# Another order of TensorE's projections and ScalarE's small steps between the units of a selective scan

## The chip, the cores and the metric

The kernel runs on one core of one Trainium2 chip. The metric is the time on the device in microseconds (us), the median of several runs. A core has TensorE (PE in the profile; its weight loads are PEld), VectorE (DVE), ScalarE (ACT), GpSimd (POOL) and SyncE (SP, which issues most of the DMAs). Each works through its own instructions in order and waits on semaphores.

## The reference

A batch of 32 images and texts goes through a patch embedding, one bidirectional selective scan layer and one mixture of experts. Cut to what matters:

```python
h = concat(embed(x), txt)                    # 32 x 274 x 192
n = layernorm(h)
x_conv, z = split(n @ in_proj_w.T)           # 384 channels each
u = silu(conv3(x_conv) + conv_b)
for k in (0, 1):                             # forwards and backwards in time
    dt_in, Bp, Cp = split(u_k @ xw_k.T)      # 48, 16, 16
    delta = softplus(dt_in @ dtw_k.T + dtb_k)
    for t: h_t = h_t-1 * exp(delta_t * A) + delta_t * u_t * B_t    # 16 states
           y_t = sum over states of h_t * C_t, + u_t * D
h = h + ((y_0 + y_1) * z) @ out_proj_w.T
h = h + experts(layernorm(h))                # 8 experts, the best one by a router
```

## The kernel before

The 384 channels are three blocks (J = 3) of 128 partitions, with 274 positions each: 822 columns. A batch element i is a loop body of 32 units u: 16 states of the forward direction (k = 0) and 16 of the backward one (k = 1). A unit is:

- ScalarE, `exps`: da_ps = exp(delta * a_neg), three instructions, into one of two PSUM buffers (`u % 2`).
- GpSimd, `times_b`: dbu_s = du * B, two units in one instruction, four units ahead.
- VectorE, `scan`: the scan over time of da_ps and dbu_s.
- the product with C: on VectorE (`times_c`, into hc, a ring of four) for 22 units, on GpSimd (into hp, a ring of two) for the ten with `u % 16` in 1, 4, 7, 10, 13.
- TensorE, `add`: adds hc or hp to y_ps by identity matmuls, one unit later for VectorE's products, three units later for GpSimd's.

`gate` on VectorE multiplies the finished y_ps by z_s, right after unit 0 of the next element. The expert stage follows after the last element.

The rest of the layer, for neighbouring elements, is put between these units by a list that is written out by hand, `USES`: (unit, kind, j, k). At that unit TensorE runs `put` ahead of its sums, into one of two PSUM banks of misc in turn, and at the next unit ScalarE copies it out with `take`, behind the exponentials of the unit after that:

- e (patch embedding, two) and t (transposes of the normalized h into hx, two) for element i + 2
- x (convolution and projection, three), dt and bc (the step and B, C inputs, from u_s), p (the delta projection, three for each direction k) for element i + 1
- z (three) for element i itself, from the hx of i
- o (output projection and residual, three) for element i - 1
- s (transposes of the second norm's output, two) and l (router logits) for element i - 2

A bank is reused by the second use after it, so `put` waits until the use before last has been copied:

```python
if not (isinstance(count, int) and count < 2):
    pe.wait_ge(misc_free, count - 1)
```

ScalarE's step u is: exponentials of unit u + 1, then `take` of the uses at unit u - 1, then a step of the sigmoid (`SG_AT`, four steps, for silu of x), of softplus (`SOFT_AT`: two steps for each direction), operations of the second layer norm of element i - 1 (`LN2_AT`, 12 operations) and of the first layer norm of element i + 2 (`LN_AT`, 13 operations), each a range of operations for a unit. `take` of p makes two copies (Abs into absx, Relu into relx); softplus works on absx.

GpSimd makes u_s (`times_sigmoid`) at unit `SILU_AT` and delta and du (`delta_du`) at units `DELTA0_AT` and `DELTA1_AT`. SP's queue loads the next patches once e 1 is done, stores h0 once the first norm's second operation is done, stores B and C once bc is copied and loads them back, broadcast to 128 partitions; it waits in order.

Of the kernel before, what the change touches and what calls it, by code (L numbers as in the profile page):

```python
# [5 lines left out]
def early_fusion_kernel(nc: bass.Bass, patches, txt, convT, conv_bias, cls, pos, inT, dw_rows, dw_b, xpT, dtT, dt_b,  # L6
# [35 lines left out]
    with top:  # L42
# [6 lines left out]
        def ps(stack, name, shape):  # L49
# [222 lines left out]

        USES = [(1, "x", 0, 0), (2, "x", 1, 0), (3, "x", 2, 0), (7, "o", 0, 0), (7, "o", 1, 0), (9, "e", 0, 0),
# [4 lines left out]

        def nth(kind, j):

            return [(u[1], u[2], u[3]) for u in USES].index((kind, j, 0))

        X_LAST, O_LAST, S_LAST, E_LAST = nth("x", 2), nth("o", 2), nth("s", 1), nth("e", 1)
        BC, Z_LAST, T_LAST = nth("bc", 0), nth("z", 2), nth("t", 1)
        AHEAD_OF = {"s": -2, "l": -2, "o": -1, "z": 0, "x": 1, "dt": 1, "bc": 1, "p": 1, "e": 2, "t": 2}
        SG_AT, SILU_AT, GATE_AT, DELTA0_AT, DELTA1_AT = (5, 6, 8, 10), 11, 0, 24, 0
        SOFT_AT = {20: (0, 0), 21: (0, 1), 30: (1, 0), 31: (1, 1)}
        LN_AT = {13: (0, 3), 14: (3, 4), 15: (4, 6), 16: (6, 7), 18: (7, 11), 24: (11, 13)}  # L290
        LN_OPS = 13
        LN2_AT = {14: (0, 1), 16: (1, 2), 22: (2, 3), 23: (3, 5), 26: (5, 6), 27: (6, 7), 29: (7, 8), 31: (8, 12)}
        LN2_OPS = 12

        def first_uses(b):
            return [u[1:] for u in USES if u[1] in ("e", "t")] if b is not None else []

        NO = 3
        FRONT = [u[1:] for u in USES if AHEAD_OF[u[1]] == 1]
        BEFORE = [(0, u) for u in first_uses(0)] + [(0, u) for u in FRONT] + [(1, u) for u in first_uses(1)]  # L300
# [4 lines left out]
        def active(i, kind):  # L305

            return 0 <= i + AHEAD_OF[kind] < B

        def number(i, n):

            if not isinstance(i, int):
                return number(2, 0) - 2 * len(USES) + len(USES) * i + n
            held = sum(active(b, u[1]) for b in range(i) for u in USES)
            return len(BEFORE) + held + sum(active(i, u[1]) for u in USES[:n] if i < B)

# [19 lines left out]
        def has(i, kind):  # L335
            return not isinstance(i, int) or active(i, kind)
# [289 lines left out]
        def _(act):  # L626
# [82 lines left out]
            def norm2(b, p, a, z, o_last):  # L709

                c = LN2_OPS * b
                mean, rstd, shift = lst2[:, 1, :], lst2[:, 4, :], lst2[:, 5, :]
                for op in range(a, z):
                    if op == 0:
                        act.wait_ge(misc_free, o_last + 1)
                        act.activation(mean, lst2[:, 0, :], ACT.Copy, scale=-1.0 / D).then_inc(ln2, 1)
                    elif op < 4:
                        t = op - 1
                        act.wait_ge(ln2, c + 1)
                        act.activation(junk[0:ROWS[t], t, :], xh[p][0:ROWS[t], t, D:2 * D], ACT.Square,  # L720
                                       bias=mean[0:ROWS[t], t:t + 1], accum_out=lst2[0:ROWS[t], 2, t:t + 1]).then_inc(ln2, 1)
                    elif op == 4:
                        act.wait_ge(ln2, c + 4)
                        act.activation(lst2[:, 3, :], lst2[:, 2, :], ACT.Ln, scale=1.0 / D, bias=c_eps[:, :]).then_inc(ln2, 1)
                    elif op == 5:
                        act.wait_ge(ln2, c + 5)
                        act.activation(rstd, lst2[:, 3, :], ACT.Exp, scale=-0.5).then_inc(ln2, 1)
                    elif op < 9:
                        t = op - 6
                        act.wait_ge(ln2, c + 6)  # L730
                        act.activation(shift[:, t:t + 1], mean[:, t:t + 1], ACT.Copy, scale=rstd[:, t:t + 1]).then_inc(ln2, 1)
                    else:
                        t = op - 9
                        act.wait_ge(ln2, c + 9)
                        act.activation(xh[p][0:ROWS[t], t, 0:D], xh[p][0:ROWS[t], t, D:2 * D], ACT.Identity,
                                       scale=rstd[0:ROWS[t], t:t + 1], bias=shift[0:ROWS[t], t:t + 1]).then_inc(ln2, 1)

            def soft(nxt, k, step):

                c = 4 * (2 * nxt + k)  # L740
                if step == 0:
                    act.wait_ge(sp_exp, c + 3)
                    act.activation(absx[:, :, :], absx[:, :, :], ACT.Exp, scale=-1.0).then_inc(sp_exp, 1)
                else:
                    act.wait_ge(sp_exp, c + 4)
                    act.activation(absx[:, :, :], absx[:, :, :], ACT.Ln, bias=1.0).then_inc(sp_ln, 1)  # L746

            def sigmoid(b, step, x_last):

                c = 3 * b  # L750
                if step == 0:
                    act.wait_ge(misc_free, x_last + 1)
                    act.activation(absx[:, :, :], relx[:, :, :], ACT.Relu, bias=c_sat[:, :]).then_inc(sg_exp, 1)
                elif step == 1:
                    act.wait_ge(sg_exp, c + 1)
                    act.activation(absx[:, :, :], absx[:, :, :], ACT.Exp, scale=-1.0, bias=c_sat[:, :]).then_inc(sg_exp, 1)
                elif step == 2:
                    act.wait_ge(sg_exp, c + 2)
                    act.activation(absx[:, :, :], absx[:, :, :], ACT.Ln, bias=1.0).then_inc(sg_exp, 1)
                else:  # L760
                    act.wait_ge(sg_exp, c + 3)
                    act.activation(absx[:, :, :], absx[:, :, :], ACT.Exp, scale=-1.0).then_inc(sg_ok, 1)
# [17 lines left out]
            def body(i, p, g):  # L780
                for u in range(UN):
# [5 lines left out]
                    if u in SG_AT and has(i, "x"):  # L787
                        sigmoid(i + 1, SG_AT.index(u), number(i, X_LAST))
                    if u in SOFT_AT and has(i, "x"):
                        soft(i + 1, *SOFT_AT[u])  # L790
                    if u in LN2_AT and has(i, "o"):
                        norm2(i - 1, 1 - p, *LN2_AT[u], number(i, O_LAST))
                    if u in LN_AT and has(i, "e"):
                        norm1(i + 2, *LN_AT[u], number(i, E_LAST))

# [504 lines left out]
```

## Time and profile before

| | |
|---|---|
| time, median of 3 runs | 3237.0 us (3236.95 to 3238.73) |
| profiled execution, its own time | 3235.09 us |
| span of the profiled execution, first to last instruction | 3233.3 us |
| mean granted clock of TensorE | 0.944 |
| instructions | 43945 |

The profile is of one execution. Times in its rows are microseconds from the span's start. A row of the timeline has start, length, engine, line of the kernel, operation, what is written and read, and in brackets the idle time before it and what ended that. Instructions of one engine overlap by some 0.1 us at their ends, so the time that a row takes from its engine is the distance to the next row's start. Clock shares are of 2.4 GHz: 0.50 is 1.2 GHz.

### The profile page before, as it was taken

How to read it: one execution, taken by the hardware profiler on the slowest of the kernel's cores; microseconds unless marked ns; L12 is line 12 of the kernel's file. 1: busy time of each engine (PE TensorE's matmuls, PEld its weight loads, DVE VectorE, ACT ScalarE, POOL GpSimd, SP SyncE). 2: the span in 40 equal slices, each digit the busy share in tenths (PEclk: the TensorE clock that was granted, in tenths of full speed). 3: DMA queues.
4: the chain of work that ended last, by engine and by line, in shares of the span. 5: the costliest groups of instructions: out<-in, count | busy, mean ns of one | idle time of the engine just before them, and what ended most of it. 6: DMA issues, size and time to landing. Idle time of an engine off the chain costs nothing.

```text
span 3233.3 us, 43945 instructions
## 1 busy us (share of the span) xinstructions
PE 2959.5 (92%) x11164; PEld 1851.9 (57%) x11164; DVE 2757.9 (85%) x2074; ACT 2302.6 (71%) x5804; POOL 2762.6 (85%) x1184
## 2 busy tenths in 40 slices
PE   5899999999999999999999999999999997389998
PEld 4555555565566556555555555555555554256665
DVE  1999999999999999999999999999999999733232
ACT  4778878777777777787777787777787776434443
POOL 3999999999999999999999999999999998433433
PEclk7999999999999999999999999999999999689999
DMA  5333333333333333333333333333333322312221
GB/s 163 115 126 132 132 131 121 124 122 131 130 130 109 123 123 121 127 131 131 129 130 125 131 131 128 123 124 118 128 131 132 124 106 103 76 50 62 61 62 49
DMA packets 72410, 375.30 MB, mean 116 GB/s; under 512 B 17739, under 2 KB 42885, under 8 KB 55493
## 3 DMA queue, kind: packets, MB, share of 16 engines
q1 hardware_dynamic: 63748, 351.30, 31.2%
q0 software_dynamic: 8512, 22.46, 2.4%
q14 instruction: 111, 0.90, 0.1%
q8 instruction: 39, 0.64, 0.1%
HBM read 343.01 MB, written 30.71 MB: 116 GB/s over the span
## 4 chain that ended last, share of the span: by engine, by line
PE 37%; DVE 33%; issue 14%; ACT 12%; POOL 2%; DVEq 1%; DMA 0%; ACTq 0%; SPq 0%; POOLq 0%
DVE da_ps L1115 21%; PE y_ps L958 10%; PE misc L899 7%; ACT da_ps L776 6%; DVE dbu_s L1115 6%; PE up_ps L1039 4%; DVE hc L1126 4%; PE y_ps L953 4%; PE dn_ps L1064 3%; PE up_ps L1045 3%; POOL dbu_s L546 1%; PE misc L911 1%; PE misc L928 1%; PE y_ps L970 1%; PE at_ps L1055 1%
## 5 line engine op out<-in xcount | busy, mean ns | idle before, releaser
L546 POOL TENSOR_TENSOR dbu_s<-rows_bc,du 128x1644 f32<-128x1644 f32 x512 | 1727.1, 3387 | 35.0 <-POOL hp L558 26.7
L776 ACT ACTIVATE da_ps<-delta,a_neg 128x274 f32<-128x274 f32 x3072 | 1340.9, 479 | 401.0 <-DVE hc L1126 316.1
L1115 DVE TENSOR_TENSOR_SCAN da_ps<-da_ps,dbu_s 128x825 f32<-128x825 f32 x704 | 1313.7, 1866 | 61.2 <-ACT da_ps L776 61.1
L958 PE MATMUL y_ps<-hc,ident 128*128 128x512 f32 (+1 forms) x2816 | 1163.4, 544 | 66.1 <-DVE hc L1126 66.0
L958 PEld LDWEIGHTS y_ps<-hc,ident 128*128 128x128 f32 x2816 | 534.1, 199 | 561.5 <-issue 415.5
L1126 DVE TENSOR_TENSOR hc<-da_ps,rows_bc 128x822 f32<-128x822 f32 x704 | 714.7, 1015 | 75.0 <-PE y_ps L958 2.8
L1115 DVE TENSOR_TENSOR_SCAN dbu_s<-da_ps,dbu_s 128x825 f32<-128x825 f32 x320 | 597.2, 1866 | 12.8 <-ACT da_ps L776 12.8
L558 POOL TENSOR_TENSOR hp<-dbu_s,rows_bc 128x822 f32<-128x822 f32 x320 | 569.8, 1781 | 35.8 <-DVE dbu_s L1115 35.7
L953 PE MATMUL y_ps<-hp,ident 128*128 128x512 f32 (+1 forms) x1280 | 504.6, 516 | 0.0
L953 PEld LDWEIGHTS y_ps<-hp,ident 128*128 128x128 f32 x1280 | 249.8, 195 | 209.6 <-issue 166.3
L899 PE MATMUL misc<-hx,inT 96*128 96x274 f32 x1152 | 281.6, 399 | 2.1 <-DVE diag_d L1095 1.5
L606 POOL DMA_INDIRECT out<-o_s,idx_u x76 | 75.0, 987 | 212.4 <-DVE o_s L1230 208.1
L899 PEld LDWEIGHTS misc<-hx,inT 96*128 96x128 f32 x1152 | 221.9, 193 | 55.3 <-issue 1.8
L1221 DVE TENSOR_TENSOR act_s<-g,up_ps 128x512 f32<-128x512 f32 x76 | 52.3, 688 | 207.8 <-ACT g L857 207.8
L857 ACT ACTIVATE g<-up_ps 128x512 f32<-128x512 f32 x76 | 45.4, 598 | 209.3 <-PE up_ps L1045 209.3
L928 PE MATMUL misc<-dt_in,dtT_s 48*128 48x274 f32 x384 | 151.5, 477 | 43.3 <-ACT relx L671 40.0
L516 POOL TENSOR_TENSOR delta<-relx,absx 128x822 f32<-128x822 f32 x64 | 123.6, 1931 | 47.4 <-ACT absx L746 47.3
L670 ACT ACTIVATE absx<-misc,dtb 128x274 f32<-128x274 f32 x192 | 91.3, 476 | 91.9 <-PE misc L928 89.7
L884 PE MATMUL misc<-convT_s,xt 128*99 128x192 f32 (+1 forms) x768 | 139.2, 332 | 9.0 <-DVE posb L1081 9.0
L1039 PE MATMUL up_ps<-rows_bc,xsT 128*128 x304 | 144.7, 599 | 0.3 <-issue 0.3
L884 PEld LDWEIGHTS misc<-convT_s,xt 128*99 128x99 f32 (+1 forms) x768 | 127.8, 169 | 20.6 <-DMA emb_bias<-in_conv_bias 9.0
L928 PEld LDWEIGHTS misc<-dt_in,dtT_s 48*128 48x128 f32 x384 | 61.0, 199 | 134.1 <-issue 59.5
(154 smaller groups left out, 3047.4 us busy)
## 6 DMA issues: line engine op xcount, KB each, us to landing
rows_bc<-bc_rows SPq DMA_DIRECT2D x128, 2192.0 KB, 8.9
xt<-in_patches SPq DMA_DIRECT2D x32, 591.0 KB, 3.8
h<-h_s SPq DMA_DIRECT2D x32, 222.8 KB
xh<-h SPq DMA_DIRECT2D x32, 222.8 KB
rows<-xh SPq DMA_DIRECT2D x32, 148.5 KB
rows<-xh SPq DMA_DIRECT2D x32, 147.0 KB
rows_bc<-in_w_head SPq DMA_DIRECT2D x1, 4096.0 KB, 12.1
rows<-xh SPq DMA_DIRECT2D x32, 115.5 KB
```

The costliest lines, as they stand in the source:

```text
L516: gp.tensor_tensor(delta[:, k, :, :], relx[:, :, :], absx[:, :, :], ALU.add).then_inc(delta_ok, 1)
L546: gp.tensor_tensor(dbu_s[:, s:s + 2, :, 1:LP], b_all[k][:, n:n + 2, :].unsqueeze(2).to_broadcast([128, 2, J, L]), du[:, k, :, :].unsqueeze ...
L558: gp.tensor_tensor(hp[:, m % RINGP, :].rearrange("p (j t) -> p j t", j=J), dbu_s[:, u % SLOTS, :, 1:LP], c_all[k][:, n:n + 1, :].to_broadc ...
L776: e = act.activation(da_ps[:, u % 2, LP * j + 1:LP * j + LP], delta[:, k, j, :], ACT.Exp, scale=a_neg[:, J * k + j, n:n + 1])
L884: mm = pe.matmul(m[0:ROWS[j], 0:D], xt[:, c, OFF[j]:OFF[j] + ROWS[j]], convT_s[:, c, :], start=(c == 0), stop=False)
L899: mm = pe.matmul(m[:, 0:L], inT3[:, h, w, 128 * j:128 * j + 128], hx[p][:, h, w:w + L], start=(h == 0 and w == 0), stop=(h == 1 and w == 2))
L928: mm = pe.matmul(m[:, 0:L], dtT_s[r, 128 * j:128 * j + 128], dt_in[r, :], start=True, stop=True)
L953: mm = pe.matmul(y_ps[:, a:b], ident[:, :], hp[:, pool_units(0, u) % RINGP, a:b], start=False, stop=last)
L958: mm = pe.matmul(y_ps[:, a:b], ident[:, :], hc[:, (dve_units(0, u) + 2 * ND * p) % RING, a:b], start=False, stop=last)
L1039: pe.matmul(up_ps[:, t % 2, n, :], xsT[t % 2][:, n, :], wh_s[:, n, bass.ds(e, 1), :].rearrange("p o h -> p (o h)"), start=True, stop=False)
L1115: dve.tensor_tensor_scan(o, a, b, 0.0, ALU.mult, ALU.add).then_inc(scan_ok, 1)
L1126: dve.tensor_tensor(hc[:, (m + 2 * ND * p) % RING, :].rearrange("p (j t) -> p j t", j=J), h, c_all[k][:, n:n + 1, :].to_broadcast([128, J, ...
```

## The change

Only the tables of the hand-written order change: at which unit of the loop body TensorE and ScalarE do each of the small steps. The instructions are the same ones, in the same number and sizes.

TensorE's uses, before to after: x 2 from unit 3 to 4; o from 7, 7, 13 to 4, 7, 7; e from 9, 10 to 12, 13; s from 12, 22 to 20, 20; z from 18, 22, 24 to 21, 21, 26; p of k = 0 from 16, 18, 19 to 16, 17, 18; p of k = 1 from 24, 26, 28 to 23, 24, 25; t from 24, 25 to 27, 29; l from 25 to 28. x 0, x 1, dt and bc stay. Where several uses share a unit, their order in the list holds.

ScalarE's steps: the sigmoid, the first layer norm and the second layer norm at other units; softplus of k = 1 one unit earlier. GpSimd's u_s at unit 13 in place of 11.

```diff
-        USES = [(1, "x", 0, 0), (2, "x", 1, 0), (3, "x", 2, 0), (7, "o", 0, 0), (7, "o", 1, 0), (9, "e", 0, 0),
-                (10, "e", 1, 0), (12, "s", 0, 0), (13, "o", 2, 0), (15, "dt", 0, 0), (16, "bc", 0, 0),
-                (16, "p", 0, 0), (18, "p", 1, 0), (18, "z", 0, 0), (19, "p", 2, 0), (22, "s", 1, 0), (22, "z", 1, 0),
-                (24, "z", 2, 0), (24, "p", 0, 1), (24, "t", 0, 0), (25, "l", 0, 0), (25, "t", 1, 0), (26, "p", 1, 1),
-                (28, "p", 2, 1)]
+        USES = [(1, "x", 0, 0), (2, "x", 1, 0), (4, "x", 2, 0), (4, "o", 0, 0), (7, "o", 1, 0), (7, "o", 2, 0),
+                (12, "e", 0, 0), (13, "e", 1, 0), (15, "dt", 0, 0), (16, "bc", 0, 0), (16, "p", 0, 0),
+                (17, "p", 1, 0), (18, "p", 2, 0), (20, "s", 0, 0), (20, "s", 1, 0), (21, "z", 0, 0), (21, "z", 1, 0),
+                (23, "p", 0, 1), (24, "p", 1, 1), (25, "p", 2, 1), (26, "z", 2, 0), (27, "t", 0, 0), (28, "l", 0, 0),
+                (29, "t", 1, 0)]
...
-        SG_AT, SILU_AT, GATE_AT, DELTA0_AT, DELTA1_AT = (5, 6, 8, 10), 11, 0, 24, 0
-        SOFT_AT = {20: (0, 0), 21: (0, 1), 30: (1, 0), 31: (1, 1)}
-        LN_AT = {13: (0, 3), 14: (3, 4), 15: (4, 6), 16: (6, 7), 18: (7, 11), 24: (11, 13)}
+        SG_AT, SILU_AT, GATE_AT, DELTA0_AT, DELTA1_AT = (6, 9, 10, 11), 13, 0, 24, 0
+        SOFT_AT = {20: (0, 0), 21: (0, 1), 29: (1, 0), 30: (1, 1)}
+        LN_AT = {4: (0, 1), 14: (1, 4), 15: (4, 6), 20: (6, 7), 23: (7, 10), 24: (10, 11), 26: (11, 13)}
         LN_OPS = 13
-        LN2_AT = {14: (0, 1), 16: (1, 2), 22: (2, 3), 23: (3, 5), 26: (5, 6), 27: (6, 7), 29: (7, 8), 31: (8, 12)}
+        LN2_AT = {10: (0, 2), 11: (2, 3), 12: (3, 5), 14: (5, 6), 17: (6, 8), 22: (8, 9), 24: (9, 10), 29: (10, 11), 30: (11, 12)}
```

## Rows read from the trace of the kernel before

**Rows 1.** The page: busy us (share of the span) and instructions by engine.

```profile
PE 2959.5 (92%) x11164; PEld 1851.9 (57%) x11164; DVE 2757.9 (85%) x2074; ACT 2302.6 (71%) x5804; POOL 2762.6 (85%) x1184
```

**Rows 2.** Waits of VectorE from 160 to 2700 us: total us, times, longest.

```profile
DVE da_ps L1115 <- ACT da_ps L776: 12.9, 16, 1.2
DVE dbu_s L1115 <- ACT da_ps L776: 12.8, 16, 1.0
DVE yg L1103 <- PE y_ps L953: 9.2, 30, 0.3
DVE hc L1126 <- PE y_ps L958: 2.8, 13, 0.5
```

**Rows 3.** The gate's line in three stretches: count, ns, first and last start.

```profile
L1103 DVE TENSOR_TENSOR yg<-y_ps,z_s x30: 1014/1015/1017, 240.1 to 2676.8; 128x822 f32<-128x822 f32 x30
...
L1103 DVE TENSOR_TENSOR yg<-y_ps,z_s x2: 1014/1015/1016, 1836.2 to 1919.2; 128x822 f32<-128x822 f32 x2
...
L1103 DVE TENSOR_TENSOR yg<-y_ps,z_s x2: 1015/1016/1016, 1666.5 to 1751.3; 128x822 f32<-128x822 f32 x2
```

**Rows 4.** Timeline of VectorE: scans of units 1, 2, 3 and 29, element 19.

```profile
1667.46 1.87 DVE L1115 TENSOR_TENSOR_SCAN dbu_s<-da_ps,dbu_s 128x825 f32<-128x825 f32 x1
1669.24 1.86 DVE L1115 TENSOR_TENSOR_SCAN da_ps<-da_ps,dbu_s 128x825 f32<-128x825 f32 x1
...
1672.14 1.87 DVE L1115 TENSOR_TENSOR_SCAN da_ps<-da_ps,dbu_s 128x825 f32<-128x825 f32 x1
...
1739.67 1.88 DVE L1115 TENSOR_TENSOR_SCAN dbu_s<-da_ps,dbu_s 128x825 f32<-128x825 f32 x1 [0.97 <-ACT da_ps L776]
```

**Rows 5.** Timeline of TensorE at units 24 to 26 of the same element.

```profile
1725.08 1.54 PE L953 MATMUL y_ps<-hp,ident 128*128 128x512 f32 x4
1726.46 1.09 PE L915 MATMUL misc<-hx,inT_z 96*128 96x274 f32 x4
1727.48 0.73 PE L928 MATMUL misc<-dt_in,dtT_s 48*128 48x274 f32 x2
1730.03 0.44 PE L892 MATMUL misc<-ident,xn 99*96 99x99 f32 x3 [1.83 <-ACT z_s L657]
1730.70 2.02 PE L911 MATMUL misc<-rw_s,x2T 96*99 96x8 f32 x12 [0.23 <-ACT relx L671]
1732.58 0.67 PE L892 MATMUL misc<-ident,xn 99*96 99x99 f32 x3
1733.04 3.03 PE L958 MATMUL y_ps<-hc,ident 128*128 128x512 f32 x4
```

**Rows 6.** Windows: busy us (instructions) by engine, then TensorE's granted clock.

```profile
1727.10:1730.50 3.40, 1.55 (x7) 0.57 (x6) 3.20 (x3) 3.40 (x9) 3.40 (x2) 1.00 0.07 17
1730.50:1740.70 10.20, 10.00 (x26) 5.78 (x27) 9.02 (x7) 7.01 (x20) 9.98 (x5) 0.50 0.33 126
...
1153.60:1164.00 10.40, 7.87 (x26) 4.31 (x25) 9.78 (x8) 8.82 (x20) 10.32 (x6) 1.00 0.24 94
```

**Rows 7.** Timeline of ScalarE at steps 24, 25 and 27 of element 19.

```profile
1727.40 0.97 ACT L706 ACTIVATE xn<-h_s,lst 98x192 f32<-98x192 f32 x2
1728.28 1.30 ACT L776 ACTIVATE da_ps<-delta,a_neg 128x274 f32<-128x274 f32 x3
1729.53 0.38 ACT L657 ACTIVATE z_s<-misc 128x274 f32<-128x274 f32 x1
...
1737.32 0.49 ACT L670 ACTIVATE absx<-misc,dtb 128x274 f32<-128x274 f32 x1 [2.34 <-PE misc L928]
...
1738.08 0.29 ACT L731 ACTIVATE lst<-lst 99x1 f32<-99x1 f32 x1
```

**Rows 8.** Timeline of TensorE at the end of element 12: sums of units 30, 31.

```profile
1156.55 1.65 PE L958 MATMUL y_ps<-hc,ident 128*128 128x512 f32 x4 [1.27 <-DVE hc L1126]
1159.46 1.65 PE L958 MATMUL y_ps<-hc,ident 128*128 128x512 f32 x4 [1.26 <-DVE hc L1126]
```

**Rows 9.** Timeline of GpSimd at unit 11 of element 19: u_s.

```profile
1692.93 1.93 POOL L529 TENSOR_TENSOR u_s<-relx,absx 128x822 f32<-128x822 f32 x1 [0.69 <-ACT absx L762]
```

## The prediction, made before the change was timed

> **What bounds the kernel now.** I read the shares by engine first. They name no bound: TensorE is at 92%, VectorE and GpSimd both at 85% [rows 1], and all three are held back by the prologue and by the expert stage at the end. So I went to the loop over the batch and asked which engine waits least there. From 160 to 2700 us VectorE's waits come to 12.9 + 12.8 + 9.2 + 2.8 = 37.7 us of 2540, that is 1.5% [rows 2]. VectorE sets the pace of the loop, and nothing that another engine saves can be worth more than these 37.7 us.
>
> The gate product runs once per batch element, so its starts give the length of one. Over 29 of them it is (2676.8 - 240.1) / 29 = 84.02 us. One of the shortest is 1919.2 - 1836.2 = 83.0 us, and the one that starts at 1666.5 takes 84.8 us [rows 3]. The short one is VectorE's own work: a unit whose state product is GpSimd's lasts 1669.24 - 1667.46 = 1.78 us, one whose product is VectorE's lasts 1672.14 - 1669.24 = 2.90 us [rows 4]. Ten and 22 of them and the gate (1.02 us and its wait) make 17.8 + 63.8 + 1.3 = 82.9 us. The excess over that is (84.02 - 83.0) x 29 = 30 us in the loop. This is what can be won.
>
> Who takes it? VectorE waits for ScalarE's exponentials 16 + 16 times, 25.7 us in all, and 13 times for TensorE to free a ring buffer, 2.8 us [rows 2]: some 16 elements with two waits each, (12.9 + 12.8) / 16 = 1.6 us an element. One such wait is that of 0.97 us before the scan of unit 29 at 1739.67 [rows 4]. Read it backwards. ScalarE was late with these exponentials because it had stood 2.34 us before absx of p (1, 1), for TensorE [rows 7]. TensorE came late to that p, at twice the usual time per matmul: the state sums at 1733.04 need some 3 us for four matmuls against 1.38 us at 1725.08 [rows 5]. The granted clock says why: it is 1.00 (2.4 GHz) from 1727.1 to 1730.5 and 0.50 (1.2 GHz) from 1730.5 to 1740.7 [rows 6]. And what did TensorE do before it fell? From the end of p at 1728.2 to the next state sum at 1733.04 it ran two small transposes and the twelve 8-column matmuls of the logits, with a gap of 1.83 us: 4.8 us with next to no columns [rows 5]. That gap is a bank's: t 0 is the second use after z 2, of the same bank of misc, and starts at 1730.03, right after ScalarE's copy of z 2 (1729.53, 0.38 us) [rows 5, 7].
>
> So the chain is: z 2, p, t 0, l and t 1 stand together at units 24 and 25; TensorE runs thin there; its clock falls; two p's are still to come, at units 26 and 28; ScalarE waits for them in order, ahead of the exponentials; VectorE waits.
>
> **The Trainium skill** (TensorE: Matmul & The Clock Gate, Terms) prices time at a reduced clock by the share of pulses lost: half of 10.2 us is 5.1 us, and sixteen times that 82 us, an estimate by the page. VectorE's rows show 1.6 us each and 25.7 us in all, since TensorE is not the engine that ends last; the sum below goes by the rows.
>
> **The change, part by part.** No instruction is added or removed, none gets another size. What moves:
>
> *The second delta's p (units 24, 26, 28 to 23, 24, 25), z 2 (24 to 26), t (24, 25 to 27, 29), l (25 to 28).* I work it out from the start of unit 26's scan as zero; units 27 to 31 and the next 0 then start at 1.78, 4.68, 7.58, 9.36, 12.26 and 15.16 [rows 4]. ScalarE in step 26: three exponentials of 1.25 us together, p (2, 1) 0.76, the two last layer norm operations 0.88 [rows 7]: done at 0.1 + 1.25 + 0.76 + 0.88 = 3.0. The exponentials of unit 28 follow, to 4.3, and are due at 4.68: on time by 0.4 us. This is the tightest step that I find on ScalarE (step 17, with bc, p and two small norm operations, leaves 0.6). z 2's copy follows, to 4.65. TensorE: z 2 waits for the copy of p (1, 1) in step 25, about -0.6, and takes 1.0; the sums of units 25 and 23, 1.38 each, last to 3.3 [rows 5]; t 0 finds its norm done at 3.0 and runs to 3.75; l waits for z 2's copy until 4.75 and takes 0.94 (half of the 1.88 at half clock) to 1.88, I take 1.0 [rows 5]: 5.8. Then the sum of unit 27, t 1, the sums of 28 and 26. The stretch without a sum shrinks from 4.8 to 5.8 - 3.3 = 2.5 us. And behind it nothing on ScalarE waits for a long job: l's copy comes in step 29, from 7.6 + 1.4 = 9.0 on, t 1's in step 30; both have 3 us in hand. All six p's are over by then; none is late even if the clock falls here. The two waits of 1.6 us per element have no cause left.
>
> *s 0 and s 1 (12, 22 to 20), z 0 and z 1 (18, 22 to 21).* s and z now use the two banks in turn, so that z 0 waits for s 0's copy, which stands in step 21 behind the exponentials: about 1.3 us of gap on TensorE, beside four state sums before and after it, 1.38 us each. The sums have a ring of four buffers behind VectorE, so a gap of 1.3 us reaches nobody. Zero; without that cover 1.3 us.
>
> *o (7, 7, 13 to 4, 7, 7), x 2 (3 to 4), e (9, 10 to 12, 13).* Their copies are short and none of them is followed at once by a unit of 1.78 us with more work than fits. Zero. SP's loads of the next patches and the store of h0 move some three units later with e 1 and the second norm operation; both are wanted half an element later. The residual loads and the load of B and C are not moved on SP; GpSimd's instructions are the same.
>
> *The sigmoid (5, 6, 8, 10 to 6, 9, 10, 11) and u_s (11 to 13).* On GpSimd u_s goes behind one hp product and one dbu_s of 3.38 us. Before, it started at 1692.93, 0.95 us into unit 11 (1667.46 plus four units of 1.78 and six of 2.90) [rows 4, 9]. Now it ends about 0.1 + 1.74 + 3.38 + 1.93 = 7.1 us after the start of unit 11, 1.3 us into unit 13. Its first user is dt at unit 15, ahead of which TensorE has the sums of units 12 and 10, not before 2.9 us into unit 13. It is in time by 1.6 us.
>
> *Softplus of the second delta (30, 31 to 29, 30), the norms.* GpSimd gets the second delta a unit earlier; it is not the bound. Zero.
>
> **The sum.** The profiled execution took 3235.1 us, 1.9 below the median of 3237.0 us. Less 30 us of excess: 3205; by the waits alone, 25.7 + 2.8 = 28.5, it is 3207. I take 29 us and leave 2 us for small waits that the new order may make: profiled 3206 + 2 = 3208, and with the 1.9 us 3210 for the median. The prologue and the expert stage are the same. The gate's 9.2 us stays: it waits for the last sums of the element, whose order is unchanged.
>
> **The rivals.**
>
> *The clock falls all the same, later, and slower is the result.* Place: t 0, l and t 1 at units 27 to 29. For it speaks that 2.5 us are still thin. The Trainium skill (TensorE: Matmul & The Clock Gate, HAM oscillation) has a rule against such orders: idle stretches between bursts send the clock back to half, each time. Against it speaks that two gaps of 1.27 and 1.26 us with one sum between them leave the clock at 1.00 [rows 6, 8]. Price: from 5.8 to 15.2 TensorE has 6.0 us of work (four sums, a transpose) before the element's end; at half speed for 10.2 us it takes 12, 2.6 us too long, and the gate waits for it. It decides from 30 / 2.6 = 12 elements of 29 on; in 16 of them it costs 42 us and the time is 3237 + 11 = 3248. A fall of a third of that length costs 1.7 us, and the wait for unit 30's product, 12.3 - 10.5 = 1.8 us, swallows it.
>
> *Part of it only.* The fall comes in part of the elements, or ScalarE's 0.4 us of slack in step 26 isn't there: half of the gain, 3222.
>
> *The change does not do what it says: a new wait for the old one.* u_s comes after TensorE has reached dt; the thin stretch then lies at unit 15, ahead of three p's, the same train as now. 1.6 us in as many elements: 3237. Against it the 1.6 us worked out above.
>
> **How the numbers follow.** 0.62 for the forecast, 3210, with 3203 (all of the 30 us and a little of the edge) to 3216. 0.12 for part of it (3216 to 3229), 0.12 for the new wait (within 6 us of 3237), 0.14 for the clock at the edge (3248, up to 3280 if every element pays). 3203 to 3230 leaves out the last two and the least of the others, some 2 in 10 and a little more. 0.2% is 6.5 us, about what a measurement of this kernel can tell from no change: faster 0.74, same 0.12, slower 0.14.
>
> **What would show it.** Right: gates 83.0 us apart throughout; VectorE's waits for ScalarE in the loop from 25.7 us to under 4; no wait of ScalarE before absx of p above 1 us; VectorE's share of the loop at 99%; no granted clock of 0.50 for 10 us between units 23 and 26. Wrong: waits of the gate for TensorE well above 9.2 us (clock at the edge), TensorE waiting for u_s before dt, or scans waiting for ScalarE at units 28 or 29.

## The result, and the profile after

The changed kernel takes 3204.4 us (median of 4 runs, 3203.33 to 3205.73). The kernel before took 3236.97 beside it (3230.79 to 3238.73). The ratio is 0.9903, with a 95% interval of 0.9886 to 0.992: 1% faster. The profiled execution of after took 3203.33 us, of which the span is 3201.5.

The page of after, span and busy line, against [rows 1]:

```profile
span 3201.5 us, 43945 instructions
...
PE 2897.8 (91%) x11164; PEld 1807.1 (56%) x11164; DVE 2754.8 (86%) x2074; ACT 2299.8 (72%) x5804; POOL 2760.7 (86%) x1184
```

The instructions are the same ones. TensorE's busy time falls by 61.7 us with no matmul less: it runs at half clock more seldom. VectorE's busy time falls by 3.1 us; why is told with the bound below.

Waits of VectorE in after from 160 to 2700 us (total us, times, longest), against [rows 2]:

```profile
DVE yg L1103 <- PE y_ps L953: 9.1, 30, 0.3
DVE hc L1126 <- DVE da_ps L1115: 2.8, 13, 0.5
```

Both waits for ScalarE's exponentials are gone. The gate's wait is what it was. So are the 13 waits before hc; only the releaser's name has changed, to VectorE's own scan.

The gate's line in after over the loop, against the first of [rows 3]:

```profile
L1103 DVE TENSOR_TENSOR yg<-y_ps,z_s x30: 1014/1015/1016, 238.2 to 2646.0; 128x822 f32<-128x822 f32 x30
```

An element now lasts (2646.0 - 238.2) / 29 = 83.03 us, against 84.02. Over 29 elements that is 28.9 us. The profiled executions differ by 3235.09 - 3203.33 = 31.8. The first gate comes 1.9 us earlier (240.1 to 238.2), and from the last gate to the end of the span it takes 555.5 us against 556.5.

The place of the old chain, TensorE's timeline in after (start, length, then idle time and releaser in brackets), against [rows 5]; first dt and z 2, then the thin stretch of element 19, then that of element 20:

```profile
1685.96 1.55 PE L924 MATMUL misc<-u_s,xpT_s 128*112 128x274 f32 x6
...
1713.83 1.19 PE L915 MATMUL misc<-hx,inT_z 96*128 96x274 f32 x4 [0.48 <-ACT relx L671]
...
1717.63 0.44 PE L892 MATMUL misc<-ident,xn 99*96 99x99 f32 x3
1719.14 1.14 PE L911 MATMUL misc<-rw_s,x2T 96*99 96x8 f32 x12 [1.08 <-ACT z_s L657]
1720.13 1.63 PE L958 MATMUL y_ps<-hc,ident 128*128 128x512 f32 x4
...
1726.87 1.65 PE L958 MATMUL y_ps<-hc,ident 128*128 128x512 f32 x4 [1.64 <-DVE hc L1126]
...
1803.20 2.68 PE L958 MATMUL y_ps<-hc,ident 128*128 128x512 f32 x4
...
1809.94 1.65 PE L958 MATMUL y_ps<-hc,ident 128*128 128x512 f32 x4 [0.38 <-DVE hc L1126]
```

Windows of after (busy us by engine, then the granted clock), against [rows 6]:

```profile
1717.60:1720.20 2.60, 1.52 (x17) 1.32 (x16) 2.50 (x3) 2.43 (x7) 2.60 (x2) 1.00 0.07 23
1720.20:1730.40 10.20, 7.11 (x23) 3.44 (x22) 9.89 (x8) 7.93 (x19) 10.20 (x5) 1.00 0.56 222
...
1803.60:1807.00 3.40, 3.40 (x8) 1.75 (x7) 3.30 (x4) 2.13 (x7) 3.40 (x2) 0.50 0.91 294
```

t 0 and l stand alone from 1717.63 to 1720.13, 2.5 us, where 4.8 us stood before. In element 19 the clock stays at 1.00 through and behind this stretch. In element 20 the same stretch is followed by 3.4 us at 0.50 from 1803.6 on, and the sum at 1803.20 takes 2.68 us for 1.63. Such a fall of 3.4 us, at units 28 and 29, stands in 12 elements of the loop. None stands at units 23 to 26, and none lasts 10 us. No VectorE wait goes with them.

ScalarE's timeline in after, step 26 of element 19, against [rows 7]:

```profile
1714.59 1.32 ACT L776 ACTIVATE da_ps<-delta,a_neg 128x274 f32<-128x274 f32 x3 [0.81 <-DVE hc L1126]
1715.84 0.47 ACT L670 ACTIVATE absx<-misc,dtb 128x274 f32<-128x274 f32 x1
...
1717.46 1.31 ACT L776 ACTIVATE da_ps<-delta,a_neg 128x274 f32<-128x274 f32 x3
1718.70 0.38 ACT L657 ACTIVATE z_s<-misc 128x274 f32<-128x274 f32 x1
```

VectorE's timeline in after, scans of units 11, 13, 26 and 28 of element 19:

```profile
1675.43 1.86 DVE L1115 TENSOR_TENSOR_SCAN da_ps<-da_ps,dbu_s 128x825 f32<-128x825 f32 x1
...
1681.23 1.87 DVE L1115 TENSOR_TENSOR_SCAN dbu_s<-da_ps,dbu_s 128x825 f32<-128x825 f32 x1
...
1714.47 1.87 DVE L1115 TENSOR_TENSOR_SCAN dbu_s<-da_ps,dbu_s 128x825 f32<-128x825 f32 x1
...
1719.14 1.87 DVE L1115 TENSOR_TENSOR_SCAN da_ps<-da_ps,dbu_s 128x825 f32<-128x825 f32 x1
```

absx of p (2, 1) starts with no wait where 2.34 us stood before absx of p (1, 1). The exponentials of unit 28 end at 1717.46 + 1.31 = 1718.77, and the scan that needs them starts at 1719.14: 0.37 us in hand.

### The profile page after: what moved, and what is told of

The parts are those of the page before. It is cut to its first block and busy times, and to the rows that moved or that the text cites. A ratio compares the mean times of both kernels' runs of the same rounds, so it can differ in the third digit from the quotient of the medians.

```text
span 3201.5 us, 43945 instructions
## 1 busy us (share of the span) xinstructions
PE 2897.8 (91%) x11164; PEld 1807.1 (56%) x11164; DVE 2754.8 (86%) x2074; ACT 2299.8 (72%) x5804; POOL 2760.7 (86%) x1184
## 5 line engine op out<-in xcount | busy, mean ns | idle before, releaser
L958 PE MATMUL y_ps<-hc,ident 128*128 128x512 f32 (+1 forms) x2816 | 1134.7, 527 | 120.1 <-DVE hc L1126 119.6
L958 PEld LDWEIGHTS y_ps<-hc,ident 128*128 128x128 f32 x2816 | 511.1, 192 | 602.4 <-issue 378.2
L1126 DVE TENSOR_TENSOR hc<-da_ps,rows_bc 128x822 f32<-128x822 f32 x704 | 714.7, 1015 | 75.0 <-DVE da_ps L1115 2.8
L953 PE MATMUL y_ps<-hp,ident 128*128 128x512 f32 (+1 forms) x1280 | 494.1, 508 | 0.0
L953 PEld LDWEIGHTS y_ps<-hp,ident 128*128 128x128 f32 x1280 | 243.1, 190 | 199.2 <-issue 153.6
L928 PE MATMUL misc<-dt_in,dtT_s 48*128 48x274 f32 x384 | 139.5, 447 | 13.8 <-ACT dt_in L659 9.4
L915 PE MATMUL misc<-hx,inT_z 96*128 96x274 f32 x384 | 105.5, 411 | 37.1 <-ACT x2T L643 22.1
L521 POOL TENSOR_TENSOR du<-delta,u_s 128x822 f32<-128x822 f32 x64 | 115.5, 1804 | 6.9 <-POOL delta L516 2.9
```

The lines of the kernel that those rows point to most:

```text
L928: mm = pe.matmul(m[:, 0:L], dtT_s[r, 128 * j:128 * j + 128], dt_in[r, :], start=True, stop=True)
L953: mm = pe.matmul(y_ps[:, a:b], ident[:, :], hp[:, pool_units(0, u) % RINGP, a:b], start=False, stop=last)
L958: mm = pe.matmul(y_ps[:, a:b], ident[:, :], hc[:, (dve_units(0, u) + 2 * ND * p) % RING, a:b], start=False, stop=last)
L1126: dve.tensor_tensor(hc[:, (m + 2 * ND * p) % RING, :].rearrange("p (j t) -> p j t", j=J), h, c_all[k][:, n:n + 1, :].to_broadcast([128, J, ...
```

## The experiments

The changes of e1 to e5 are to the kernel before, those of e6 to e10 to the changed kernel. The kernel before took 3234.4 to 3235.7 us on the chips of these runs. "DVE<-ACT" below is VectorE's waits for the exponentials from 160 to 2700 us, 25.7 us before.

**1. All p's ahead of the thin stretch (e1_p_first).** The second delta's p's at once, z 2 as well; t and l hardly moved.

```diff
-                (24, "z", 2, 0), (24, "p", 0, 1), (24, "t", 0, 0), (25, "l", 0, 0), (25, "t", 1, 0), (26, "p", 1, 1),
-                (28, "p", 2, 1)]
+                (23, "z", 2, 0), (23, "p", 0, 1), (24, "p", 1, 1), (24, "t", 0, 0), (25, "p", 2, 1), (25, "l", 0, 0),
+                (25, "t", 1, 0)]
```

> The kernel before with one part of the change: z 2 at unit 23 and the three p of the second delta at 23, 24, 25; t and l stay at 24 and 25, so a stretch with few columns stays there, and so may the fall of TensorE's clock. Theory (a chain of two links: the thin stretch lowers the clock, and a p that comes after the fall holds ScalarE and so VectorE): no p follows the fall, so VectorE's 25.7 us of waits for the exponentials go and the time is 3204 to 3210, whether or not the granted clock falls to 0.50. Rival 'the clock alone' (a fall costs VectorE whatever stands behind it): if the clock falls as often and as long as before, the time stays within 6 us of 3237. Rival 'ScalarE's other steps' (softplus, norms and u_s at other units give the gain): 3237, since they are as before.

Measured: 3254.02 us (3250.65 to 3255.65), ratio 1.0067 [1.005, 1.0084]: slower. The expectation fell: DVE<-ACT is 39.3 us. TensorE's timeline of e1 in element 20, then VectorE's scan of unit 27 in element 20 and in element 9, then a window of element 20:

```profile
1814.42 1.19 PE L915 MATMUL misc<-hx,inT_z 96*128 96x274 f32 x4 [2.36 <-ACT x2T L643]
...
1816.20 2.93 PE L958 MATMUL y_ps<-hc,ident 128*128 128x512 f32 x4
...
1820.85 0.73 PE L928 MATMUL misc<-dt_in,dtT_s 48*128 48x274 f32 x2
```

```profile
1824.06 1.88 DVE L1115 TENSOR_TENSOR_SCAN da_ps<-da_ps,dbu_s 128x825 f32<-128x825 f32 x1 [2.00 <-ACT da_ps L776]
...
893.39 1.88 DVE L1115 TENSOR_TENSOR_SCAN da_ps<-da_ps,dbu_s 128x825 f32<-128x825 f32 x1 [0.30 <-ACT da_ps L776]
```

```profile
1816.40:1819.80 3.40, 3.40 (x6) 1.49 (x6) 3.30 (x3) 3.37 (x9) 3.40 (x2) 0.50 0.02 4
```

z 2 now reuses the bank of s 1 and waits 2.36 us for ScalarE's copy of it (x2T). This is a new thin stretch, and it lies ahead of the p's. The clock falls behind it for 3.4 us, p (1, 1) comes late at 1820.85, and the scan of unit 27 waits 2.00 us. From element 15 on the clock falls so, and an element lasts 85.3 us (this one from 1755.6 to 1840.9). In elements 4 to 14 it doesn't fall there, but behind the last p, for 6.8 or 3.4 us in turn, and in every second one also at unit 20, for 3.4 us; an element lasts 83.5 to 83.8 (element 9, 826.7 to 910.2: 83.5). There the scan of unit 27 waits 0.30 us. In element 9 the clock falls behind the last p at 894.8, after that wait, so the 0.30 us are the price of this order and not of that fall. Behind the falls of 6.8 us a second wait follows, 0.26 us at unit 28. One kernel so shows both cases: the fall ahead of this p costs 1.7 us more before the scan (2.00 against 0.30), a fall behind the last one 0.3 us or nothing.

**2. z 2, t and l later, the p's nearly where they were (e2_thin_later).**

```diff
+                (24, "p", 0, 1), (26, "p", 1, 1), (26, "z", 2, 0), (27, "t", 0, 0), (28, "p", 2, 1), (28, "l", 0, 0),
+                (29, "t", 1, 0)]
```

> The kernel before with the other part alone: z 2, t 0, l and t 1 to units 26, 27, 28 and 29, the p's of the second delta still at 24, 26 and 28. Theory: the waits for a copy between them are spread out, the stretch without state sums is cut by sums and by a p, the granted clock has no fall of 10 us ahead of a p, and VectorE's waits for the exponentials go: 3204 to 3212. Rival 'order alone' (what helps is that the p's stand ahead of z 2, t and l and early): the p at 28 is as late as before, 3230 to 3240. Rival 'ScalarE's other steps': 3237.

Measured: 3221.93 (3219.9 to 3222.32), ratio 0.9963 [0.9949, 0.9977]: faster, but above the 3212 that was the upper end. VectorE's waits in e2, beside the 2.8 us before hc, and TensorE and VectorE around the end of element 21:

```profile
DVE yg L1103 <- PE y_ps L953: 26.6, 30, 1.6
```

```profile
1898.76 2.02 PE L911 MATMUL misc<-rw_s,x2T 96*99 96x8 f32 x12 [1.25 <-ACT hx L653]
1900.64 3.09 PE L958 MATMUL y_ps<-hc,ident 128*128 128x512 f32 x4
...
1907.52 2.67 PE L958 MATMUL y_ps<-hc,ident 128*128 128x512 f32 x7
```

```profile
1911.96 1.01 DVE L1103 TENSOR_TENSOR yg<-y_ps,z_s 128x822 f32<-128x822 f32 x1 [1.52 <-PE y_ps L953]
```

The whole DVE<-ACT is gone with the thin stretch moved alone: the train of waits began there. But the clock now falls from unit 28 on, for 6.8 us in every second element and for 3.4 us in the others. After the falls of 6.8 us TensorE has no idle time left before the gate, and the gate waits 1.5 us for 0.3; after those of 3.4 us it waits 0.3 as before. This is the first rival of the prediction, the clock at the edge, in half of the elements and at half of its price: 26.6 - 9.2 = 17.4 us, where 25.7 were won.

**3. The sigmoid, u_s and softplus moved, nothing else (e3_act_steps).**

```diff
-        SG_AT, SILU_AT, GATE_AT, DELTA0_AT, DELTA1_AT = (5, 6, 8, 10), 11, 0, 24, 0
-        SOFT_AT = {20: (0, 0), 21: (0, 1), 30: (1, 0), 31: (1, 1)}
+        SG_AT, SILU_AT, GATE_AT, DELTA0_AT, DELTA1_AT = (6, 9, 10, 11), 13, 0, 24, 0
+        SOFT_AT = {20: (0, 0), 21: (0, 1), 29: (1, 0), 30: (1, 1)}
```

> The kernel before with only ScalarE's sigmoid steps (6, 9, 10, 11), softplus of the second delta (29, 30) and GpSimd's u_s (13) as in the changed kernel; TensorE's order as before. Theory: these do not touch the chain; clock, waits and time as before, 3230 to 3240. Rival 'ScalarE's other steps': GpSimd's 36 us of waits for softplus go and with them the gain comes, 3204 to 3212.

Measured: 3244.75 (3242.24 to 3245.69), ratio 1.0035 [1.0022, 1.0048]. VectorE's waits in e3:

```profile
DVE da_ps L1115 <- ACT da_ps L776: 23.5, 19, 1.8
DVE dbu_s L1115 <- ACT da_ps L776: 12.3, 13, 1.0
```

DVE<-ACT is 35.8 us, 10.1 more, and the time 10.4 more, above the 3230 to 3240 expected. Without the new places of the p's these steps win nothing. The longest wait grows from 1.2 to 1.8 us: softplus now stands at step 29, right behind the copies of the last p, which is still late.

**4 and 5. The old order with TensorE kept at work (e4_filler, e5_filler_pe_only).** Eleven matmuls of 128 columns are added in the thin stretch. They write columns of y_ps that nothing reads, so the computation is unchanged. e4 also sets these columns to zero once, with one VectorE instruction ahead of the loop (the diff's last line); e5 has the matmuls alone.

```diff
+            FILL = {("t", 0): 6, ("l", 0): 1, ("t", 1): 4}
...
+                        for _ in range(FILL.get((kind, j), 0)):
+                            pe.matmul(y_ps[:, J * L:J * L + 128], ident[:, :], ident[:, :], start=False, stop=False)
...
+            dve.memset(y_ps[:, J * L:1024], 0.0).then_inc(set2, 1)
```

> The kernel before, order untouched, with eleven more matmuls of 128 columns an element (identity times identity, into 128 columns of y_ps that nobody reads; VectorE clears them once): six ahead of t 0, one ahead of l, four ahead of t 1. TensorE has some 2.4 us more work per element, most of it in the gaps in which it waited. Theory: TensorE isn't thin any more at units 24 and 25, the granted clock stays at 1.00 there, p comes in time and VectorE's 25.7 us of waits go: 3204 to 3212 with more work. Rivals 'order alone' and 'ScalarE's other steps': nothing is reordered, so 3237, or up to 10 us more for the added work.

> As e4_filler, without the clearing of the 128 columns, so that VectorE's program is the one of before to the instruction and only TensorE's is longer. In e4_filler the waits for the exponentials fell from 25.7 to 3.7 us, but VectorE had 39 us of idle time of another kind, 12 times at the end of every second element. Theory (thin stretch, clock, late p): no fall of the clock at units 24 to 30, waits for the exponentials under 5 us, and without VectorE's new instruction no new idle time: 3204 to 3214. Rival: the filler itself costs what it saves (its time goes into the p's), 3230 to 3250. Rival 'order': nothing is reordered, 3237.

Measured: e4 3246.88 (3245.54 to 3249.36), ratio 1.0041 [1.0027, 1.0055], far above its 3204 to 3212; e5 3211.45 (3210.59 to 3215.0), ratio 0.9931 [0.9915, 0.9948]. VectorE's waits in e4; then in e5, with a window and a scan of unit 27 in element 6:

```profile
DVE da_ps L1121 <- issue: 39.0, 12, 3.5
...
DVE da_ps L1121 <- ACT da_ps L776: 3.7, 4, 1.2
```

```profile
DVE da_ps L1119 <- ACT da_ps L776: 9.3, 8, 1.2
...
620.80:627.60 6.80, 6.77 (x10) 3.35 (x11) 6.70 (x5) 6.28 (x14) 6.10 (x3) 0.50 0.97 352
...
639.64 1.88 DVE L1119 TENSOR_TENSOR_SCAN da_ps<-da_ps,dbu_s 128x825 f32<-128x825 f32 x1 [1.15 <-ACT da_ps L776]
```

e5 is the cleanest test of the clock: no step moved, TensorE given more work, and 23 us won. DVE<-ACT falls from 25.7 to 9.3 us, where under 5 was expected. No fall stands at units 24 to 30 any more. The eight waits that are left are in just the eight elements with another fall, of 6.8 us at unit 19; behind falls of 3.4 us at unit 20 no scan waits. In e4 it falls to 3.7, so the clock's part holds there too, but VectorE idles 12 times before a scan, up to 3.5 us, waiting for nothing that the profile shows. These stand at the end of every second element and cost more than was won.

**6. The thin steps together at unit 27, in the changed kernel (e6_fall_at_edge).**

```diff
-                (23, "p", 0, 1), (24, "p", 1, 1), (25, "p", 2, 1), (26, "z", 2, 0), (27, "t", 0, 0), (28, "l", 0, 0),
-                (29, "t", 1, 0)]
+                (23, "p", 0, 1), (24, "p", 1, 1), (25, "p", 2, 1), (26, "z", 2, 0), (27, "t", 0, 0), (27, "l", 0, 0),
+                (27, "t", 1, 0)]
```

> The changed kernel with t 0, l and t 1 together at unit 27 (after: 27, 28, 29), all p's ahead of them. l waits for z 2's copy and t 1 for t 0's, with no state sum between: the stretch without sums grows from 2.5 to some 3.6 us. This is the rival of the prediction, the clock at the edge of the element, on purpose. Theory: a fall of the granted clock of 7 to 10 us at units 28 to 31 in most elements, no wait for the exponentials, since no p follows, and the gate's wait for TensorE grows from 9.1 us by 1.3 to 2.6 us in each of these elements: 3220 to 3270. Rival (a fall after the last p costs nothing): 3204.

Measured: 3203.67 (3202.99 to 3205.49), ratio 0.9909 [0.9892, 0.9925]: the same as after, and a miss. A window and TensorE's timeline of e6:

```profile
1804.60:1808.00 3.40, 3.15 (x7) 1.92 (x8) 3.30 (x4) 2.59 (x7) 3.40 (x2) 0.50 0.92 315
```

```profile
1805.34 4.28 PE L958 MATMUL y_ps<-hc,ident 128*128 128x512 f32 x8
...
1813.67 1.65 PE L958 MATMUL y_ps<-hc,ident 128*128 128x512 f32 x4 [1.26 <-DVE hc L1126]
```

The clock falls now in 19 elements, for 3.4 us in 15 and for 6.8 us in four. The two sums at 1805.34 take 4.28 us. Yet TensorE still idles 1.26 us before the last sum but one, since VectorE's product comes later. The falls of 6.8 us use up TensorE's idle time before the gate; the gate's wait stays at 9.1 us in 30 even so. A fall behind the last p, with idle time before the gate that covers it, costs nothing. In e2, with a p, l and t 1 still to come at units 28 and 29, there was less of it.

**7. Only the first norm's operations and TensorE's uses moved (e7_norm_only).** The changed kernel with the sigmoid, u_s, softplus and the second norm as before.

```diff
+        SG_AT, SILU_AT, GATE_AT, DELTA0_AT, DELTA1_AT = (5, 6, 8, 10), 11, 0, 24, 0
+        SOFT_AT = {20: (0, 0), 21: (0, 1), 30: (1, 0), 31: (1, 1)}
...
+        LN2_AT = {14: (0, 1), 16: (1, 2), 22: (2, 3), 23: (3, 5), 26: (5, 6), 27: (6, 7), 29: (7, 8), 31: (8, 12)}
```

> The changed kernel with ScalarE's sigmoid, softplus and second norm and GpSimd's u_s at the units of before; only the first norm's steps stay changed, since e 1 is copied later. Theory: TensorE's order is what counts, 3202 to 3210. Rival (ScalarE's steps had to be moved with it, as the p's are copied at 24 to 26 now): scans wait for the exponentials, 3212 to 3230.

Measured: 3225.69 (3224.08 to 3226.57), ratio 0.9973 [0.9964, 0.9983], 21 us above after. VectorE's waits in e7, and ScalarE's timeline at its steps 5 and 6 in element 19:

```profile
DVE dbu_s L1115 <- ACT da_ps L776: 7.8, 30, 0.3
DVE da_ps L1115 <- ACT da_ps L776: 7.1, 30, 0.2
```

```profile
1676.63 0.49 ACT L637 ACTIVATE relx<-misc,dwb 128x274 f32<-128x274 f32 x1 [0.80 <-PE misc L899]
1677.93 0.33 ACT L640 ACTIVATE xh<-misc 99x192 f32<-99x192 f32 x1 [0.81 <-PE misc L937]
...
1678.25 0.97 ACT L753 ACTIVATE absx<-relx,c_sat 128x822 f32<-128x822 f32 x1
1679.12 1.30 ACT L776 ACTIVATE da_ps<-delta,a_neg 128x274 f32<-128x274 f32 x3
```

The copies of x 2 and o 0 each wait 0.8 us for TensorE. Behind them comes the sigmoid's first step, 0.87 us, and only then the exponentials of unit 7; the scans of units 7 and 8 start late, in every element. These two waits make 14.9 us by their rows; with some 0.1 us more for each of the 60 (see the bound below) they are the 21 us. So x 2 and o at unit 4 are free only because the sigmoid moved out of steps 5 and 6.

**8 to 11. The gate's wait, with the changed kernel again beside them.** e8: the gate one unit later, and x 1 from unit 2 to 3. e9 and e10: the sigmoid's first step as well, from 6 to 7 or to 8. The diff is that of e9.

```diff
-        USES = [(1, "x", 0, 0), (2, "x", 1, 0), (4, "x", 2, 0), (4, "o", 0, 0), (7, "o", 1, 0), (7, "o", 2, 0),
+        USES = [(1, "x", 0, 0), (3, "x", 1, 0), (4, "x", 2, 0), (4, "o", 0, 0), (7, "o", 1, 0), (7, "o", 2, 0),
...
-        SG_AT, SILU_AT, GATE_AT, DELTA0_AT, DELTA1_AT = (6, 9, 10, 11), 13, 0, 24, 0
+        SG_AT, SILU_AT, GATE_AT, DELTA0_AT, DELTA1_AT = (7, 9, 10, 11), 13, 1, 24, 0
```

> A version that should beat both: the changed kernel with the gate after unit 1's scan in place of unit 0's product, where it waits 0.3 us for TensorE's last sums of the element in each of them (9.1 us in all), and x 1 from unit 2 to 3, so that its copy comes behind the exponentials of unit 5 and not ahead of them. Theory: the gate's wait goes, VectorE has 0.3 to 0.4 us less per element: 3192 to 3198. Rival (the skip product on TensorE waits for the gate, and the x's are late by what the gate is later): 3204 or more.

> The order after with the gate one unit later, x 1 at unit 3, and the sigmoid's first step at step 7 in place of 6. Theory: the 0.27 us before scan 8 in each element is the price of that step ahead of unit 8's exponentials; with the step behind them, the exponentials start right at unit 7 and end 1.4 us into it, 0.4 before they are due. The gate's 9.1 us stay gone: 3192 to 3198, period 82.6 to 82.75. Rival (another wait takes its place, such as the exponentials of unit 9, or u_s late): 3200 to 3204.

> As the run with the step at 7, but the sigmoid's first step at step 8, behind two copies of o. Theory: the copy of o 2 waits for TensorE until 0.4 us into unit 9, and the step then ends at 1.4 us of unit 9, so that unit 10's exponentials end at 2.7 us, 0.2 before they are due: the same as with 7, 3192 to 3198, if that slack holds; if not, a wait of 0.1 to 0.3 us before scan 10, 3197 to 3204.

> The changed kernel itself on the same chip, to compare the two others with it: 3201 to 3206.

Measured: e8 3201.67 (3199.32 to 3202.3), ratio 0.9901 [0.9884, 0.9917]; e9 3192.69 (3191.96 to 3193.8), 0.9874 [0.9858, 0.9891]; e10 3201.25 (3200.48 to 3202.01), 0.9901 [0.9884, 0.9917]; the changed kernel again 3204.04 (3203.08 to 3205.19), 0.9909 [0.9893, 0.9926]. VectorE's waits in e8, e10 and e9:

```profile
DVE da_ps L1115 <- ACT da_ps L776: 5.4, 30, 0.2
```

```profile
DVE da_ps L1115 <- ACT da_ps L776: 6.5, 30, 0.2
```

```profile
DVE hc L1126 <- DVE da_ps L1115: 2.4, 12, 0.2
DVE hc L1126 <- PE y_ps L958: 0.5, 1, 0.5
```

The gate's line in e9 over the loop:

```profile
L1103 DVE TENSOR_TENSOR yg<-y_ps,z_s x30: 989/990/993, 239.6 to 2635.9; 128x822 f32<-128x822 f32 x30
```

In e8 the gate no longer waits, but scan 8 does, behind the sigmoid's first step, and the time is above the 3192 to 3198 expected. In e10 that wait has moved to scan 11, where step 8's copies of o and the sigmoid crowd. In e9 neither is left: VectorE waits 2.9 us in the whole loop, an element lasts (2635.9 - 239.6) / 29 = 82.63 us, and the kernel is 11.4 us faster than the changed one on the same chip. What is left of the loop is VectorE's own work.

## Why the prediction was right, step by step

**The bound and what can be won: right for the change, too low as a bound.** VectorE sets the pace, and the 30 us of excess over the shortest element was the gain: 28.9 us in the loop. The other sum, by the waits, gave 28.5 for a wrong reason. Of it 25.7 us went; the 2.8 us before hc [rows 2] never belonged to this chain. They stand in after, e2, e5 and e6 alike. Their cause stays open. The other 3 us are a cost that no wait row shows. A scan that needn't wait starts 0.09 us before the instruction ahead of it ends (1667.46 + 1.87 against 1669.24 [rows 4]); one that has waited doesn't. For 32 waits that is 2.9 us, about the 3.1 us by which VectorE's busy time fell. So a wait costs some 0.1 us more than its row, and the 37.7 us of [rows 2] are not the most that can be won: e9 takes (84.02 - 82.63) x 29 = 40.3 us out of the loop.

**The chain: right, and shown link by link.** Thin stretch: moved alone (e2), it takes all 25.7 us with it. Clock: with the thin stretch filled and nothing moved (e5), 16.4 of the 25.7 us go. Late p: within e1, the fall ahead of a p costs 1.7 us, a fall behind the last p 0.3 us or nothing. The kernel before shows the clock's part by itself, which the prediction passed over. Its order is the same in every element, but the clock falls for 10.2 us in 16 of the 29; these are the 16 with the two waits. In the other 13 the falls last 3.4 or 6.8 us, no scan waits for the exponentials, and an element lasts 82.9 to 83.3 us. Here is the fall in the short one of [rows 3], from 1836.2 to 1919.2, and ScalarE at p (1, 1) behind it:

```profile
1901.20:1904.60 3.40, 3.40 (x12) 1.91 (x11) 3.30 (x3) 2.74 (x9) 3.18 (x2) 0.50 0.00 0
...
1905.57 0.49 ACT L670 ACTIVATE absx<-misc,dtb 128x274 f32<-128x274 f32 x1 [1.62 <-PE misc L928]
```

ScalarE still stands 1.62 us for this p, against 2.34, and VectorE doesn't wait. So not every fall ahead of a p costs something: what costs is a p that is late by more than ScalarE has in hand.

**The thin stretch of 2.5 us: right to the row.** It was worked out from unit 26's scan, here 1714.47: z 2 from -0.6 (1713.83: -0.64), the exponentials of unit 28 from 3.0 to 4.3 (2.99 to 4.30), 0.4 us in hand (0.37), z 2's copy to 4.65 (4.61), l until 5.8 (the next sum at 5.66).

**"Nothing follows it": right, and it was what counted.** The clock does still fall in 12 elements. The prediction priced such a case: a fall of a third of the length costs 1.7 us, and the idle time before unit 30's sum swallows it. That is what after shows: without a fall TensorE idles 1.64 us before that sum (1726.87, element 19), behind a fall of 3.4 us it idles 0.38 (1809.94, element 20). The Trainium skill (TensorE: Matmul & The Clock Gate, HAM oscillation) says that idle stretches between bursts send the clock back each time; the trace agrees for 12 elements of after and 19 of e6, and no time follows from it there. By the Trainium skill (TensorE: Matmul & The Clock Gate, Terms) the falls of 10.2 us in the kernel before were worth an estimated 82 us; the loop gave 28.9, and the measurement decides.

**The rivals.** The gain did not come in part only, since ScalarE's slack in step 26 was there, and no new wait took the place of the old one. The first rival's price was too high. It said 2.6 us per element, for a fall of 10.2 us at the edge. No kernel had one there. e2's falls of 6.8 us cost 1.2 us each (1.52 against some 0.3), in every second element, and its falls of 3.4 us nothing; e6's, of 3.4 to 6.8 us, nothing.

**u_s and z 0: right.** u_s was to end 7.1 us after unit 11's scan, 1.3 into unit 13. GpSimd's timeline in after:

```profile
1680.70 1.93 POOL L529 TENSOR_TENSOR u_s<-relx,absx 128x822 f32<-128x822 f32 x1
```

It ends at 1682.63, 7.2 us after 1675.43 and 1.4 after 1681.23. dt starts at 1685.96, 3.3 us later, where at least 1.6 were forecast. TensorE's gap before z was to be 1.3 us and to reach nobody; it is 0.75 us (before z 0 at 1703.22), and no VectorE wait stands there.

**"Zero" for x 2, o and the sigmoid: right only as one.** The prediction put their costs at nothing each, by itself. e7 shows that x 2 and o cost 21 us if the sigmoid stays in steps 5 and 6, and e3 that the sigmoid and softplus cost 10 us if the p's stay late. The cover of each was the move of the other, and the prediction didn't name it. Nor was ScalarE's part free: in after its copies of o wait for TensorE 60 times, 50.8 us in all, where the kernel before has no such wait; VectorE's rows show none of it.

**The sum: 4.7 us too high for the profiled execution** (3208 against 3203.3), 5.6 for the median (3210 against 3204.4). The term that was mis-sized is the 2 us kept for small new waits: VectorE's waits show none. The rest, 2.9 us, lies outside the 29 elements, most of it in the 1.9 us by which the first gate starts earlier. The prediction took those parts as the same. In the second profile of the changed kernel (e11) the first gate starts at 238.7, in e6 at 239.1; so part of this is the spread of the prologue from run to run.

**The signs:** the gates 83.03 us apart, DVE<-ACT at 0, no wait before absx and no fall at units 23 to 26 came as written. VectorE's share of the loop at 99% did not. By the windows it is busy for this share:

```profile
240.00:2646.00 2406.00, 2249.42 (x8194) 1387.74 (x8192) 2328.97 (x1595) 1909.74 (x4934) 2329.95 (x900) 0.99 0.36 127
```

That is 2329.0 / 2406.0 = 96.8%. It waits only 11.9 us of the loop; the rest is the 0.1 us between a scan and its product (1646.66 + 1.87 to 1648.63), which no wait row names. The mark was set on the wrong view.

## What to carry to other kernels

When the pacing engine's waits lead back to a clock that fell, look for the thin stretch before the fall, and for what comes after it in order. Thin steps were harmless here behind the last job that another engine waits for, with idle time before the next deadline; ahead of such a job they cost a wait wherever the fall made it later than that engine had time in hand. And a wait can be worth more than its row: look at what overlaps when there is none. Price steps that are moved together also one at a time: a "zero" may be the cover that its neighbour gives.

## What was not expected

One VectorE instruction ahead of the loop (e4 against e5) goes with 12 stops of up to 3.5 us, 39.0 us in all, before a scan at the end of every second element, with no releaser in the profile. ScalarE has 12 such stops of up to 1.5 us at the same place in the kernel before, 15.2 us in all, and none in after; e7, with ScalarE's old sigmoid, softplus and second norm, has them again (12, 14.4 us), and VectorE waits for none of them. No run here tells what they are.

The gate takes 990 ns after unit 1 (e9) and 1015 after unit 0 (after), for the same operation and shape. And VectorE stands some 0.1 us longer at unit 14 of every second element, in before as in after; the 13 waits before hc are these.
